# Attention batches of 64 steps, a shorter lag with two product places, and count and gather code without loops, in a four-layer graph network

**Profiler page.** One profiled execution on the slowest core, in us unless ns is written; L12 is line 12 of the kernel. 1 busy time (PEld: TensorE's weight loads), 2 busy tenths in 40 slices (PEclk: granted clock), 3 DMA queues, 4 the chain that ended last, 5 costly groups with the idle time before them and its releaser, 6 DMA issues. The chain is left out here.

```text
span 6067.7 us, 86224 instructions
## 1 busy us (share of the span) xinstructions
PE 3441.7 (57%) x19727; PEld 2855.6 (47%) x19772; DVE 3921.2 (65%) x11404; ACT 2056.1 (34%) x4961; POOL 2505.6 (41%) x2621
## 2 busy tenths in 40 slices
PE   1764555555515834444767456666653456766652
PEld 1331555555504623333766356665643355666642
DVE  5871777777557776777123457777756457777755
ACT  0554444444400002222000025554551025554551
POOL 0001777777700000000000577777710677777710
PEclk9886666566657976666888557777755557777755
DMA  3665555555513623333653466666630466666630
GB/s 93 248 269 208 147 146 149 147 147 147 154 52 109 187 76 138 139 143 140 248 195 145 136 176 200 201 201 201 200 92 19 136 175 201 200 200 200 197 95 27
DMA packets 606932, 953.38 MB, mean 157 GB/s; under 512 B 66962, under 2 KB 402626, under 8 KB 588948
## 3 DMA queue, kind: packets, MB, share of 16 engines
q1 hardware_dynamic: 483820, 625.21, 30.8%
q0 software_dynamic: 117744, 321.81, 19.0%
q10 hardware_dynamic: 5048, 2.49, 0.2%
HBM read 575.92 MB, written 373.33 MB: 156 GB/s over the span
## 5 line engine op out<-in xcount | busy, mean ns | idle before, releaser
L1369 POOL DMA_INDIRECT k_rows<-kv_conv,index_stage x1616 | 1607.3, 995 | 479.5 <-issue 417.7
L1915 PE MATMUL pA<-summands,onehot_sum 128*128 128x136 f32 x3232 | 716.0, 387 | 446.2 <-DVE summands L1815 444.7
L1903 PE MATMUL pQX<-QX,onehotT 128*128 x3232 | 705.1, 385 | 412.8 <-DVE weight_terms L1771 352.1
L1369 POOL DMA_INDIRECT k_rows<-fused_table,index_stage x808 | 822.8, 1018 | 239.9 <-issue 195.1
L1915 PEld LDWEIGHTS pA<-summands,onehot_sum 128*128 128x128 f32 x3232 | 610.5, 274 | 530.1 <-DVE summands L1815 529.5
L1903 PEld LDWEIGHTS pQX<-QX,onehotT 128*128 128x128 f32 x3232 | 616.2, 281 | 483.5 <-issue 482.3
L1353 POOL COPY index_stage<-src_i 128x16 int32 (+1 forms) x102 | 25.4, 249 | 1962.0 <-POOLq L1708 1961.6
L1966 ACT ACTIVATE away<-iota,dloc 128x128 f32<-128x128 f32 x1616 | 516.0, 390 | 722.7 <-PE pA L1915 720.0
L1550 PE MATMUL pQX<-QX,onehotT 128*128 x1616 | 454.9, 453 | 463.1 <-DVE rule_scores L1515 448.5
L1770 DVE TENSOR_TENSOR products<-k_rows,pQX 128x512 f32<-128x512 f32 x404 | 276.5, 684 | 518.1 <-DMA k_rows<-kv_conv,index_stage 514.0
L1550 PEld LDWEIGHTS pQX<-QX,onehotT 128*128 128x128 f32 x1616 | 379.3, 293 | 486.1 <-issue 486.1
(11 more groups left out here) (475 smaller groups left out, 6512.2 us busy)
## 6 DMA issues: line engine op xcount, KB each, us to landing
second_halves<-k_rows SPq DMA_DIRECT2D x606, 256.0 KB, 3.1
v_rows_back<-second_halves SPq DMA_DIRECT2D x404, 256.0 KB
fused_table<-fused_rows SPq DMA_DIRECT2D x200, 512.0 KB, 5.2
pair_matrices<-counts SPq DMA_DIRECT2D x88, 1024.0 KB, 3.9
pair_counts<-pair_matrices SPq DMA_DIRECT2D x50, 1600.0 KB, 6.3
rows<-second_halves SPq DMA_DIRECT2D x202, 256.0 KB, 2.8
k_rows<-kv_conv,index_stage POOLq DMA_INDIRECT x1616
k_rows<-fused_table,index_stage POOLq DMA_INDIRECT x808
```

What stands on the lines that cost most here:

```text
L1369: pool.indirect_dma_start(out=slots[:, g, e, :], out_offset=None, in_=table, in_offset=bass.IndirectOffsetOnAxis(ap=stage[:, place, k:k + ...
L1903: ins = pe.matmul(pQX[:, e, 0:D + H], OT[:, (n - 1) % 2, e, :], net.QX[:, bass.ds(t, 1), 0:D + H], start=True, stop=True)
L1915: ins = pe.matmul(pA[:, e // 2, (e % 2) * 256:(e % 2) * 256 + width], OS[:, b, e, :], M[:, b, e, :], start=True, stop=True)
```

**Starting point.**

- median of 3 runs (lowest to highest): 6048.31 us (6044.45 to 6048.82)
- profiled execution, its own time: 6069.5 us
- its span in the trace: 6067.7 us
- mean granted clock of TensorE: 0.698
- busy: TensorE, VectorE, ScalarE, GpSimd: 57%, 65%, 34%, 41%
- gathers of the relation pass, first to last start: 589.0 to 1666.7 us
- one-hots of the counting stage, first to last start: 2258.5 to 2911.3 us
- gathers of the two conv passes, first to last start: 3371.2 to 5792.3 us

**Computes.**

```
# L1 and L2: plain sums over edges
h = segment_sum(xs[s], d, num_segments=N)
# L3, twice: attention of the edges into one node, four heads of 32
k_j = k[src] + e
alpha = einsum('ehc,ehc->eh', q[tgt], k_j) / sqrt(C)
amax = segment_max(alpha, tgt, num_segments=n)
ex = exp(alpha - amax[tgt])
denom = segment_sum(ex, tgt, num_segments=n)
a = ex / denom[tgt]
msg = (v[src] + e) * a[..., None]
out = segment_sum(msg, tgt, num_segments=n).reshape(n, HID)
```

**Modification.** Six parts. (1) One-hots, counting matmuls and evictions of the counting stage are written out for all 88 spans, with constant columns and semaphore values in place of registers. (2) The gathers are written out for all 202 groups in all three passes; the index column is read where it lies, and the copy to a small staging tile is gone. (3) A batch of the conv pass has 64 steps in place of 128, so there are 13 batches in place of 7, and the lag goes from 41 groups to 25; scores are kept for 256 steps. (4) Summands of a group are made ahead of the additions of the group before. (5) Behind the last gather, every other group's products go to the PSUM place of the expanded queries, and TensorE waits for the additions of two groups back. (6) The flags of the rows are laid out for batches of 64.

```diff
-        def spans(eng, body):
-            with eng.Fori(0, bk.SPANS // 2) as i:
-                for b in range(2):
-                    body(i, b, 2 * i + b)
+        def spans(body):
+            for n in range(bk.SPANS):
+                body(n // 2, n % 2, n)
...
-                        col = bass.ds(n * SPAN + e, 1)
+                        col = slice(n * SPAN + e, n * SPAN + e + 1)
                         dve.tensor_scalar(OHS[:, b, e, :], iota[:, :], local[:, 1, col], None, ALU.is_equal)
...
-                    pe.load(regs, table[0:1, bass.ds(n * WORDS, SPAN + 1)])
+                    pe.load(regs, table[0:1, n * WORDS:n * WORDS + SPAN + 1])
...
-def gather_rows(net, pool, taken, slots, indices, table, gathered, spilled=None):
...
-    def copy_indices(i, place):
-        pool.tensor_copy(stage[:, place, :], indices[:, bass.ds(i * IT, IT)]).then_inc(net.staged.sem, 1)
...
-    with pool.Fori(0, pairs) as j:
-        iteration(2 * j, 0)
-        iteration(2 * j + 1, 1)
...
+def gather_rows(net, pool, taken, slots, indices, table, gathered, spilled):
+    for n in range(1, net.GROUPS + 1):
+        g = (n - 1) % NG
+        pool.wait_ge(*taken(n))
+        pool.sem_inc(net.pool_turn, 1)
+        pool.wait_ge(spilled.sem, spilled.after(n))
+        pool.sem_inc(net.pool_turn, 1)
+        for e in range(GS):
+            k = (n - 1) * GS + e
+            pool.indirect_dma_start(out=slots[:, g, e, :], out_offset=None, in_=table,
+                                    in_offset=bass.IndirectOffsetOnAxis(ap=indices[:, k:k + 1], axis=0)
+                                    ).then_inc(gathered[g].sem, 16)
...
+BATCH = 64
...
-    batches = [Batch(net, k) for k in range(net.RG)]
-    LAG = P // GS + 9
+    batches = [Batch(net, k) for k in range(net.NB)]
+    LAG = BATCH // GS + 9
+    KEPT = 4 * BATCH
...
+        def spread(m):
+
+            return m + LAG > G and m % 2
+
+        def products_of(m, e):
+            if spread(m):
+                return pQX[:, e, 0:width]
+            return pA[:, e // 2, (e % 2) * 256:(e % 2) * 256 + width]
...
                 for n in range(1, END + 1):
                     if ours(n):
                         score(n)
+                    if ours(n - LAG):
+                        weigh(n - LAG)
                     if ours(n - LAG - 1):
                         add(n - LAG - 1)
-                    if ours(n - LAG):
-                        weigh(n - LAG)
                     for j, bt in after.get(n, ()):
                         rows(j, bt)
...
-                    if m > 1:
-                        pe.wait_ge(added.sem, added.after(GS * (m - 1)))
+                    if spread(m):
+                        pe.wait_ge(taken.sem, taken.after(G + NG))
+                    free = m - 2 if m + LAG - 1 > G else m - 1
+                    if free > 0:
+                        pe.wait_ge(added.sem, added.after(GS * free))
                     for e in range(GS):
-                        ins = pe.matmul(pA[:, e // 2, (e % 2) * 256:(e % 2) * 256 + width], OS[:, b, e, :],
-                                        M[:, b, e, :], start=True, stop=True)
+                        ins = pe.matmul(products_of(m, e), OS[:, b, e, :], M[:, b, e, :], start=True, stop=True)
                     ins.then_inc(summed.sem, 1)
```

More of the change, by code:

```diff
@@ L135, in gather_sems @@
         self.loops += 1
-        self.staged = self.loop_sem("indices_staged")
         return [self.loop_sem(f"gathered{g}") for g in range(NG)]
@@ L903, in onehots @@
                             ins.then_inc(onehot_ready.sem, 1)
-                spans(dve, onehots)
+                spans(onehots)
             @block.tensor
@@ L927, in count @@
                               stop=True, skip_group_check=True).then_inc(counted.sem, 1)
-                spans(pe, count)
+                spans(count)
             @block.scalar
@@ L940, in evict @@
                     ins.then_inc(evicted.sem, 1)
-                spans(act, evict)
+                spans(evict)
             @block.sync
@@ L948, in _, with keep @@
                     sp.sem_inc(kept[b].sem, 16)
-                for n in range(bk.SPANS):
-                    i, b = divmod(n, 2)
+                def keep(i, b, n):
                     at = n * WORDS + SPAN + 1
@@ L958, in _ @@
                                  AS[:, b, 0:SPAN, :]).then_inc(kept[b].sem, 16)
+                spans(keep)
                 for b in range(2):
@@ L1014, in edge_fields @@
         inr = net.sb(sc, "row_in", [P, RG, P])
-        flag = net.flag_rows[:, :, 0:P]
-        hole = net.hole_rows
+        flag = net.sb(sc, "row_flag", [P, RG, P])
+        hole = net.sb(sc, "row_hole", [P, RG, P])
         ri = net.sb(sc, "row_i", [P, RG, P], I32)
@@ L1025, in _ @@
                     link(dve.memset(b[:, S:net.SP], 0))
-                link(dve.memset(net.flag_rows[:, :, P], 0.0))
                 src, dloc = F["src"], F["dloc"]
@@ L1086, in _ @@
                 sp.wait_ge(net.stored.sem, net.stored.after(32))
[L1087 to L1091, removed]
+                per_batch = BATCH * P
+                sp.dma_start(net.flag_rows[:, :, :], bass.AP(tensor=net.lin.tensor, offset=0, ap=[
+                    [P, BATCH], [per_batch, net.NB], [1, P + 1]])).then_inc(net.loaded.sem, 16)
+                sp.dma_start(net.hole_rows[:, :, :], net.lin[1, 0:net.NB * per_batch].rearrange(
+                    "(b p q) -> p b q", p=BATCH, q=P)).then_inc(net.loaded.sem, 16)
                 sp.dma_start(net.hole[:, :], net.lin[1, 0:net.V].rearrange("(p q) -> p q", p=P)
@@ L1340, in rule_terms @@
     net.pe_done.passed(3)
-def gather_rows(net, pool, taken, slots, indices, table, gathered, spilled=None):
-    stage = net.index_stage
-    def copy_indices(i, place):
-        pool.tensor_copy(stage[:, place, :], indices[:, bass.ds(i * IT, IT)]).then_inc(net.staged.sem, 1)
[L1355 to L1374, removed]
-    with pool.Fori(0, pairs) as j:
-        iteration(2 * j, 0)
-        iteration(2 * j + 1, 1)
-    for i in range(2 * pairs, net.ITERS):
-        iteration(i, i % 2, i == net.ITERS - 1)
+def gather_rows(net, pool, taken, slots, indices, table, gathered, spilled):
[10 more added lines that the diff above has]
+                                    ).then_inc(gathered[g].sem, 16)
 def groups_in(net, i):
@@ L1454, in relation_scores @@
         half = net.sb(sc, "ident_ones_half", [P, P + 1], BF16)
-        net.index_stage = net.sb(sc, "index_stage", [P, 2, IT], I32)
         so.place(sc)
@@ L1606, in __init__ @@
         self.k = k
-        self.first, self.last = k * P // GS + 1, min(net.GROUPS, (k + 1) * P // GS)
-        self.step, self.rows = k * P, (self.last - self.first + 1) * GS
+        self.first, self.last = k * BATCH // GS + 1, min(net.GROUPS, (k + 1) * BATCH // GS)
+        self.step, self.rows = k * BATCH, (self.last - self.first + 1) * GS
 def run_flags(net):
-    nc, RG, H = net.nc, net.RG, net.HEADS
+    nc, NB, H = net.nc, net.NB, net.HEADS
+    BANK = 512 // BATCH
     with ExitStack() as sc:
-        edge = net.sb(sc, "run_flags", [P, 2, RG])
-        wide_edge = net.sb(sc, "run_flags_wide", [P, 2, RG, H])
+        edge = net.sb(sc, "run_flags", [BATCH, 2, NB])
+        wide_edge = net.sb(sc, "run_flags_wide", [BATCH, 2, NB, H])
         pt = [net.ps(sc, f"run_flags_turned{k}", [P, 2, 512]) for k in range(2)]
@@ L1627, in _ @@
                     link(dve.tensor_copy(net.row_flags[:, k, 0:512], pt[k][0:H, 0, :]))
-                    link(dve.tensor_copy(net.row_flags[:, k, 512:RG * P], pt[k][0:H, 1, 0:RG * P - 512]))
+                    link(dve.tensor_copy(net.row_flags[:, k, 512:NB * BATCH],
+                                         pt[k][0:H, 1, 0:NB * BATCH - 512]))
             @block.tensor
@@ L1633, in _ @@
                 for k in range(2):
-                    for g in range(RG):
-                        ins = pe.transpose(pt[k][0:H, g // 4, (g % 4) * P:(g % 4 + 1) * P], wide_edge[:, k, g, :],
-                                           net.ident[:, :])
+                    for g in range(NB):
+                        at = g % BANK * BATCH
+                        ins = pe.transpose(pt[k][0:H, g // BANK, at:at + BATCH], wide_edge[:, k, g, :],
+                                           net.ident[0:BATCH, 0:BATCH])
                 ins.then_inc(net.pe_done.sem, 1)
@@ L1674, in conv_pass @@
         acc = [net.acc, net.sb(sc, "more_sums", [P, NT, width])]
[L1675 to L1678, removed]
+        weights = net.sb(sc, "head_weights", [P, KEPT, 2 * H])
+        score_of = weights[:, :, 0:H]
+        IN = net.sb(sc, "row_scores", [BATCH, H, P])
+        UP = net.sb(sc, "row_tops_so_far", [BATCH, H, P])
+        TOP = net.sb(sc, "row_tops", [BATCH, H, P])
+        carry = net.sb(sc, "row_states", [H, 2, BATCH + 1])
         state = net.sb(sc, "run_state", [H, 1])
-        start = net.sb(sc, "row_starts", [P, 2, H])
+        start = net.sb(sc, "row_starts", [BATCH, 2, H])
```

(36 more changed lines are left out.)

**Estimate beforehand.** It took VectorE's one-hots to bound counting, TensorE or ScalarE the drains, and GpSimd the gather passes. Savings of 180 (counting), 180 (drains) and 40 us (gathers) summed to 400 us, giving 5648 us, range 5550 to 5780 us.

**After the run.**

| | before | changed |
|---|---|---|
| median (lowest to highest) | 6047.75 us (6044.45 to 6048.82) | 5814.97 us (5813.84 to 5815.71) |
| span of the profiled execution | 6067.7 us | 5813.5 us |
| mean granted clock of TensorE | 0.698 | 0.734 |

A forecast was written before the change was run, and what follows sets the result against it.

The forecast's parts named there:

- 161 us for the old drain: Conv pass, behind the last gather: 41 groups at 3.93 us each, products, additions and next summands one after the other.
- 72 us for the new drain: Conv pass: 25 groups at 2.4 us, 60 us, plus some 12 us for the last batch's row steps; 90 us less each layer.
- I read the 6.55 us as the cost of the loop's turn: Counting of pairs: TensorE's 6.55 us idle at the head of a turn is loop cost and goes when written out.
- 180 us to the counting stage: Counting of pairs written out: about 485 us instead of 664, 180 us less.
- its 180 us: Saving forecast for the counting stage, and likewise for both layers' drains together at 90 us each.
- The forecast pace for the stage: Counting of pairs: VectorE's 5.5 us a span sets it, TensorE's 4.3 us and a register load close behind; 88 spans.
- VectorE's work lengthens it: Counting stage, rival in the small-stores run: register load slow because VectorE works; loads stay 7 us, stage 610 to 630 us.
- 40 us had been forecast for three passes: Three gather passes at GpSimd's pace: 153 index copies at 0.25 us each leave its queue with their gaps; 40 us net.
- the price of the smaller batches: Conv layers: 13 batches instead of 7 cost VectorE some 75 us more each, nearly all while it waits for gathers.
- The way to end slower: Unlooped gathers reach GpSimd late: 0.17 us more for each of 2424 eats 400 us; 0.20 gives 6133 us; slower 0.03.

**Why the prediction missed its range.**

**What made the kernel faster.** The two drains behind the last gathers did: from the last gather to the last addition the kernel before took 175.5 and 175.4 us, the changed one 71.6 and 72.6, together 207 of the 254 us between the two profiled spans. The prediction's reason for it, fewer groups and a faster pace, held. It forecast 161 us for the old drain, 14 us too few, because it gave the last batch's row steps to the new kernel alone. Its 72 us for the new drain met the measured time partly by luck: it had 25 groups at 2.4 us and 12 us for the row steps, while at the measured 2.1 us the groups make 53 us and 19 us are left for the rest. Three parts share the gain, each shown by undoing it alone: batches of 128 steps (a lag of 41 groups) made the drains 107 and 106 us and the kernel 54 us slower; additions ahead of the next summands made them 112 us each and the kernel 57 us slower; one PSUM place for the products made them 98 and 97 us and the kernel 42 us slower (each difference good to some 14 us). The last two don't add up as they stand: with the old order the second place brings no overlap, since summands, products and additions still wait for each other in a ring of 3.9 us a group, and with one place the pace is 3.4 us. Only with both does ScalarE, 2.1 us a group, become the limit.

The pace has a share in it that the prediction didn't name. In the kernel before TensorE ran the drain at 1.2 GHz (granted clock 0.50 from 4440 us on, 17 us behind the last gather), 2.18 us for a group's products; in the later part of the changed kernel's drains the granted clock is 0.75 to 0.96 and the products take 1.17 us. With one place it stayed at 0.50. How much of the 42 us is clock and how much overlap isn't settled.

**The step that failed: "I read the 6.55 us as the cost of the loop's turn".** The prediction gave 180 us to the counting stage, and 36 us came: 662.9 us became 626.5 us. TensorE stood idle ahead of every second span, for 6.55 us in the turn that was read, and that is not the turn of a loop: in the kernel with no loop there it is 7.1 to 7.3 us. The loop had carried two spans a turn, so "every second span" looked like "every turn"; but the trace of the kernel before could have told them apart. In it TensorE's branch, 0.22 us long, stands at 2409.0 us, ahead of the other span of the turn, where the idle time is 1.51 us; the 6.55 us, which the prediction put at the head of a turn, lie in its middle. The long idle time is a load of 17 place registers from SBUF, which the views of busy engines don't count and which is seen only when its source line is asked for: 1.35 us in even spans, 7.1 us on average in odd ones. Its length comes from where the words lie. A span's row in the table had 18 words, 72 bytes, so the odd loads began 8 bytes beside a multiple of 16. With the rows padded to 80 bytes and nothing else changed in that stage, the loads take 1.4 to 3.1 us, the counting stage 460.7 us, and the whole kernel 0.9331 of the kernel before (0.9315 to 0.9346), 172 us less than the changed kernel. Applied to 6048 us that is 5643 us, where 5648 us had been forecast; so close a match is luck, since the padded stage saves 202 us and the drains 207 us, each over its 180 us, and the gathers give far less than their 40 us. The forecast pace for the stage, 5.5 us a span by VectorE's one-hots, was sound (460.7 us / 88 = 5.2 us); its way was blocked by something that writing out loops doesn't touch. The 36 us that did come are 0.8 us for each pair of spans: from the start of the short load to that of the long one it took 4.7 us on average and now 4.1 us, and from there to the next short load 10.3 and now 10.1 us, though the long load itself grew from 6.5 to 7.1 us. How much of that was the branch and how much the loop's register work isn't parted.

The stores' DMA adds the other 3 us of a long load. With 64 KB a span stored instead of 1 MB (one run), the odd loads took 4.1 us and the stage 495.5 us; in the changed kernel the first odd load, nearly over before the first store's DMA began, took 4.30 us. An aligned load is lengthened too, from 1.37 us without DMA around it to at most 3.07 us. That VectorE's work lengthens it was a rival; in the padded kernel the first two loads, 1.38 and 1.37 us, run before any store while VectorE makes one-hots, which speaks against it.

The Trainium skill, page "Runtime: NRT & Kernel Launch", section "Instruction fetch mechanics", says that a taken branch whose target lies outside the fetched window breaks the sequential prefetch and stalls the engine. The long idle time is no such stall: it has no branch in it, and it was not shorter with the branch gone. The same section gives about 200 ns a register for TENSOR_LOAD, even in bulk; the page describes such loads from HBM, and these read SBUF. Those that start 8 bytes off come near that figure, 4.1 us / 17 = 0.24 us; those at a multiple of 16 bytes do not, 1.35 us / 17 = 0.08 us, and here the measurement decides.

**The gathers.** 40 us had been forecast for three passes; they gave 7 us (15 less in the relation pass, 8 and 1 more in the two conv passes). The copies of indices were priced as if all their time stood in GpSimd's way. They stood in the gaps between groups, which shrank only from 355 to 305 ns on average in the relation pass and from 328 and 334 to 305 ns in the conv passes, 5 to 10 us a pass. In the conv passes that gain was lost again, because the gathers themselves grew, from 992 and 998 ns on average to 1007 and 1006 ns, 12 and 7 us over 808 gathers. The prediction had put the price of the smaller batches nearly at nothing. With batches of 128 steps the two passes took 1053.5 and 1050.5 us instead of 1059.4 and 1058.8, but with batches of 64 and the old order on VectorE 1054.1 and 1053.1, so batches and order seem to share it. By what way VectorE's work lengthens a gather was not tried.

**The way to end slower** that the prediction named, gathers outside a loop that reach GpSimd late, did not occur: the gaps between gathers of one group are 305 ns in both kernels.

**What to carry to other kernels.**

Where an engine is idle on "issue", ask for the instructions of its sequencer at the source lines in between before giving the time a name, and see on which side of the loop's branch it lies. Where a pattern has the period of a loop that is unrolled by two, look for what else has the period two, an address above all. Where registers are loaded from SBUF in bulk, try their first word at a multiple of 16 bytes, and a moment without large DMA traffic: here the first was worth 172 us. A drain behind the last transfer is paid in full: count its groups, look for the ring of waits that sets its pace, and expect a second buffer to help only when the order on the engines lets it be used.

**What the runs showed of the hardware.**

- A load of 17 words from SBUF into TensorE's registers took 1.35 us where the words began a multiple of 16 bytes behind the table's start (even spans of 72-byte rows, whose places run through all four multiples within 64 bytes) and 4.1 us where they began 8 bytes beside one, both with little or no DMA around them. With 1 MB stores running they took up to 3.07 and 7.52 us. Other offsets, such as 4 or 12 bytes, were not tried.
- In the kernel before, the taken branch of the counting loop took TensorE's sequencer 0.22 us (median of 44).
- A constant address in place of a register did not change VectorE's one-hots much: 251 ns each before and 246 ns after (medians), though each had an address instruction of 57 ns on the sequencer before.
- TensorE's granted clock was 0.50 where a drain ran at 3.4 to 3.9 us a group (4440 to 4560 us in the kernel before, 4400 to 4487 with the old order, 4408 to 4480 with one place), and 0.75 to 0.96 where it ran at 2.1 us a group.
